# One narrow-head attention routine for five sublayers of a four-layer decoder, and a different order of the first loads

## The chip, the cores and the metric

The kernel runs on the 8 cores of one Trainium2 chip (two dies, cores 0 to 3 and 4 to 7). Every core runs the same program on its own data and they exchange nothing. The metric is device time in microseconds (us) of the slowest core. Engines: TensorE (PE), VectorE (DVE), ScalarE (ACT), GpSimd (POOL), SyncE (SP, which issues the DMAs here).

## The reference

A decoder of four layers on x of 4 x 512 x 128 with a context of 4 x 77 x 128. Each layer is self-attention, cross-attention to the context and a feed-forward block, twelve sublayers in all, and each is `x = x + f(layernorm(x))`. Five of them have 16 heads of 8 features:

- sublayer 0: causal self-attention with rotary embedding;
- sublayers 1, 7 and 10: cross-attention to the 77 context rows, `softmax(q k^T / sqrt(8)) v`, then an output projection;
- sublayer 9: self-attention with `lambda * gauss(i - j)` added to the scores.

The others are a random-feature attention (3), a cross-attention with heads of 64 (4), a talking-heads attention with a top-64 selection (6) and four mixtures of experts (2, 5, 8, 11). All arithmetic is float32.

## The kernel before

Two cores share one batch row. Sublayers 0 to 8 are computed for all 512 tokens (NT = 4 tiles of 128) on both; in sublayer 9 each core goes over to its own 256 tokens (`core.mine`, OWN = 2 tiles), and 10 and 11 work on these. `build` (L2359 on) loads the input, runs the twelve sublayers in order, each as its own block that ends with a barrier of all engines (`end_pass`, L154 to L158), and stores the result. The order inside a sublayer is written out by hand, one in-order list for each engine, with semaphore waits between them. SP has one task in a sublayer, `prefetch` (L144 to L152): it issues the load of the next sublayer's weights into the other half of the arena.

**The start** (L2379 to L2395). SP issues x, the constants, bias rows, `spread_all` (340 KB, used by the cross-attentions), the context and the expert indices, then the weights of sublayer 0 in two parts, of which the second holds the `stack` matrices. It then waits for all six of the first loads, and the other engines wait for SP at the block's end.

**Layer norm** (`Norm`). DVE makes the statistics of each tile, POOL the power -1/2 (L233), DVE normalises (L200), PE first runs two warm-up products (L239) and then transposes the tiles (L243), and ACT copies the result out as `xnT` (L253).

**`self_attention`** (sublayers 0 and 9) treats four heads as one stack, so there are NSTACK = 4 stacks. Q and K are split in a high and a low part of the fast float32r kind (L363, L370). A product with a 0/1 matrix `stack` (L384, L389, 128 rows deep) lays four heads out in groups of 32 rows, and ACT and DVE copy them to KS and QS (L623, L626, L698). `score` (L472 to L479) makes scores with queries on partitions, DVE takes the extreme value of each head (L719, L723), and `shift_queries` (L496, L501) puts that value as one more row beside the queries (copied to QM by ACT at L638). `scores_T` (L520 to L526) makes the scores again with keys on partitions, already shifted, so that ACT's exponential (L648) gives the transposed softmax. `weigh` (L539) multiplies it with values, one column of ones among them: four products with 32 output columns each, in the four column groups of the array. ACT copies the result (L656), `turn_sums` (L551) turns it back, and DVE divides (L736, L738). At the end PE turns the outputs (L589), ACT copies them (L671), PE projects (L593) and DVE adds to x (L760). In sublayer 0 ACT waits for the second part of the weights (L605) and copies `stack` (L606) before it copies `xnT`.

**`cross_attention`** with dh = 8 (sublayers 1, 7, 10) goes unit by unit, a unit being one query tile with eight heads: 8 units, or 4 in sublayer 10. POOL masks K for each head (L900). PE makes float32 scores of 8 x 77 (L969), DVE takes the maximum and subtracts it (L1106, L1110), ACT takes the exponential (L1060), PE turns it in five pieces (L978), ACT and DVE copy these (L1050, L1119), PE weighs (L994, ten products), DVE divides (L1132, L1136), and each finished tile is turned, projected and added on its own (L1007, L1016, L1017, L1100). V is first spread over the rows of these pieces (L931, L1084).

Of the kernel before, what the change touches and what calls it, by code (L numbers as in the profile page):

```python
# [13 lines left out]
F32 = mybir.dt.float32  # L14
F32R = mybir.dt.float32r
# [5 lines left out]
P = 128  # L21
# [8 lines left out]
SC = 77  # L30
E = 8
# [19 lines left out]

CONST, NCONST = columns(("ident", P), ("head8", NH), ("head64", NH), ("expert_no", E), ("minus_half", NT), ("minus_one", 2), ("later", 8), ("own", SHARE), ("stack_of", 4), ("shift_row", 4))

STACK, ROLES, SHIFT_ROW = 4, 4, 24
NSTACK = NH // STACK
ROPE, NROPE = columns(("cos", S), ("sin", S), ("wq_swapped", D), ("wk_swapped", D), ("causal", P), ("causalT", P), ("stack", NSTACK * 4 * P))
PRIOR, NPRIOR = columns(("gauss", OWN * S), ("gaussT", NT * OWN * P), ("lam", 1), ("stack", NSTACK * 4 * P))
ATT8, NATT8 = columns(("wq", D), ("wk", D), ("wv", D), ("wo", D), ("bq", 1), ("bk", 1), ("bv", 1))
# [9 lines left out]
SELF_ROPE = {**ATT8, **{k: (c + NATT8, n) for k, (c, n) in ROPE.items()}}  # L68
SELF_PRIOR = {**ATT8, **{k: (c + NATT8, n) for k, (c, n) in PRIOR.items()}}
ARENA = max(NATT8 + NROPE, NATT8 + NPRIOR, NFAVOR, NATT64, NTALK, NFF0, NFF1, NFF2, NFF3)  # L70
# [5 lines left out]
WIDTHS = [NATT8 + NROPE, NATT8, NFF0, NFAVOR, NATT64, NFF1, NTALK, NATT8, NFF2, NATT8 + NPRIOR, NATT8, NFF3]  # L76

HALF = NH // 2  # L80
NSPREAD = -(-HALF * SC // P)
SPREAD, NALLSPREAD = columns(("rows", NSPREAD * P), ("heads", NSPREAD * HALF))
# [28 lines left out]
class Step:  # L111
# [164 lines left out]
def self_attention(core, index, pieces, rows, rope):  # L276
# [4 lines left out]
    nq = NT if rope else OWN  # L281
    NQ = nq * P
    NC = NT if rope else NT // 2
    HR = ROLES * dh
    SHIFT = SHIFT_ROW
    UNITS = [(t, c) for t in reversed(range(NT)) for c in range(t + 1)] if rope else [(t, g) for t in range(nq) for g in range(STACK)]
# [3 lines left out]
    WARM_OPEN = (2, 2) if rope else (1, 0)  # L290
# [6 lines left out]
    def pieces_of(c):  # L297

        if rope:
            return [(c, c * P, NQ - c * P, c * P)]  # L300
# [2300 lines left out]
```

## Time and profile before

| | |
|---|---|
| three timed runs, median (lowest to highest) | 1091.89 us (1091.07 to 1094.32) |
| the profiled execution, its own time | 1091.24 us |
| its span, slowest core (core 4) | 1088.8 us |
| spans of the eight cores | 1059.2 to 1088.8 us |
| PE busy on core 4 | 932.5 us (86%) |
| DVE, ACT, POOL busy on core 4 | 678.0, 424.8, 330.8 us |
| mean granted clock, core 4, as a share of 2.4 GHz | 0.879 |

Between the profiled execution's own time and its span lie 2.4 us. Busy shares are averages over twelve sublayers with different limits, so the stages have to be read one by one: SP's timeline gives their borders, since it issues one DMA at the start of each sublayer.

### The profile page before, as it was taken

What the parts mean: (1) busy time and instruction counts of PE and PEld (TensorE: products, weight loads), DVE (VectorE), ACT (ScalarE), POOL (GpSimd) and SP (SyncE); (2) the same over time, 40 slices, a digit from 0 to 9 for tenths busy, and PEclk for the clock granted to TensorE, in tenths of its full rate; (3) what the DMA queues carried; (4) which work ended last, traced back from release to release, by engine and by line L of the source; (5) the groups of instructions that cost most, each with busy time, mean ns of one, the idle gap of its engine ahead of it and who ended that gap; (6) DMA issues with size and microseconds to landing.
All of it is one profiled execution on the core that took longest, in us unless ns stands there. A gap on an engine that the chain in (4) does not pass through costs nothing. (4 is left out here: it accounts for less than half of the span.)

```text
span 1088.8 us, 16631 instructions; the slowest of 8 cores (1059.2 to 1088.8 us)
## 1 busy us (share of the span) xinstructions
PE 932.5 (86%) x5322; PEld 726.7 (67%) x5322; DVE 678.0 (62%) x2560; ACT 424.8 (39%) x1000; POOL 330.8 (30%) x582
## 2 busy tenths in 40 slices
PE   5998888889899787787787987899999889979878
PEld 2675667558679565566565766677777668948567
DVE  2643555538422189999999999996770641254254
ACT  2653333323243345444343434333231234464233
POOL 2002042230120116446455455644351221030213
PEclk8998989989999889996898988867557979999878
DMA  4003001040110000000000000000000320000300
GB/s 115 1 2 116 1 22 48 31 154 2 52 61 1 11 1 1 1 1 1 1 1 1 1 2 2 1 1 1 1 2 1 158 87 1 1 10 2 127 5 6
DMA packets 2823, 28.06 MB, mean 26 GB/s; under 512 B 561, under 2 KB 817, under 8 KB 1586
## 3 DMA queue, kind: packets, MB, share of 16 engines
q1 hardware_dynamic: 2738, 27.01, 6.8%
q8 instruction: 43, 0.70, 0.3%
q14 instruction: 42, 0.34, 0.1%
HBM read 26.88 MB, written 0.13 MB: 25 GB/s over the span
## 5 line engine op out<-in xcount | busy, mean ns | idle before, releaser
L2302 DVE MAX8 top<-arena_even 128x8 f32<-128x192 f32 (+30 forms) x473 | 162.7, 384 | 0.0
L2307 DVE MATCH_REPLACE8 arena_even<-top,arena_even 128x264 f32<-128x264 f32 (+46 forms) x409 | 152.8, 379 | 0.0
L2080 PE MATMUL ps_c<-arena_odd 128*128 128x128 f32 (+1 forms) x448 | 90.0, 338 | 18.6 <-ACT AT L2217 11.6
L233 POOL TENSOR_TENSOR ln_rstd<-ln_var,consts 128x1 f32<-128x1 f32 x48 | 25.2, 549 | 237.0 <-DVE ln_var L193 237.0
L2080 PEld LDWEIGHTS ps_c<-arena_odd 128*128 128x128 f32 (+1 forms) x448 | 62.8, 197 | 34.6 <-issue 17.4
L1427 DVE SCALAR_TENSOR_TENSOR X<-ps_y,cw,X 128x128 f32<-128x128 f32 x90 | 25.4, 344 | 83.7 <-PE ps_y L1265 83.7
L2197 ACT ACTIVATE arena_odd<-Dk,nb 128x264 f32<-128x264 f32 (+31 forms) x64 | 36.0, 563 | 99.3 <-POOL Dk L2002 99.1
L2000 POOL TENSOR_SCALAR Dk<-Dt,kth 128x520 f32<-128x520 f32 (+24 forms) x25 | 49.3, 1973 | 71.6 <-DVE kth L2318 71.6
L2009 POOL TENSOR_TENSOR rden<-den,consts 128x1 f32<-128x1 f32 x64 | 35.7, 558 | 104.8 <-ACT arena_odd L2197 90.6
L2058 PE MATMUL ps_m<-arena_even 128*128 128x264 f32 (+55 forms) x112 | 50.9, 544 | 14.2 <-ACT arena_even L2171 14.1
L2002 POOL TENSOR_TENSOR Dk<-Dt,Dk 128x264 f32<-128x264 f32 (+31 forms) x64 | 55.9, 873 | 5.3
L1915 PE MATMUL ps_c<-QB,KT 128*128 128x128 f32 (+1 forms) x288 | 44.0, 316 | 14.5 <-ACT AT L2217 13.6
L2048 PE MATMUL ps_t<-consts,ST 128*128 128x128 f32 (+1 forms) x224 | 45.4, 300 | 8.9 <-ACT ST L1926 8.9
L1250 PE MATMUL ps_a<-x_high,w_high 128*128 128x512 f32 (+1 forms) x98 | 46.9, 478 | 7.1 <-DVE hT L1438 5.7
L648 ACT ACTIVATE PT<-ps_p 128x1024 f32<-128x1024 f32 (+3 forms) x48 | 38.4, 812 | 35.1 <-PE ps_p L526 18.3
L2217 ACT ACTIVATE AT<-ps_c 128x128 f32<-128x128 f32 (+1 forms) x224 | 42.6, 269 | 22.4 <-PE ps_c L2080 22.1
L2000 POOL TENSOR_SCALAR Dk<-Dt,top 128x264 f32<-128x264 f32 (+38 forms) x39 | 40.5, 1039 | 34.4 <-DVE top L2302 33.2
L1915 PEld LDWEIGHTS ps_c<-QB,KT 128*128 128x128 f32 (+1 forms) x288 | 40.4, 215 | 15.0 <-issue 14.9
L1265 PEld LDWEIGHTS ps_y<-arena_even,hT 128*128 128x128 f32 x360 | 46.7, 191 | 4.7 <-DVE hT L1438 0.7
L1265 PE MATMUL ps_y<-arena_even,hT 128*128 128x128 f32 x360 | 47.4, 275 | 0.6 <-DVE hT L1438 0.5
L2048 PEld LDWEIGHTS ps_t<-consts,ST 128*128 128x128 f32 (+1 forms) x224 | 31.8, 170 | 22.5 <-ACT ST L1926 10.9
L1926 ACT ACTIVATE ST<-ps_c 128x1024 f32<-128x1024 f32 (+1 forms) x25 | 25.5, 1021 | 46.6 <-PE ps_c L1915 46.6
(401 smaller groups left out, 2294.9 us busy)
## 6 DMA issues: line engine op xcount, KB each, us to landing
arena_even<-w_dram SPq DMA_DIRECT2D x1, 4180.0 KB, 12.3
arena_odd<-w_dram SPq DMA_DIRECT2D x1, 4100.0 KB, 13.3
arena_odd<-w_dram SPq DMA_DIRECT2D x1, 3460.0 KB, 11.0
arena_even<-w_dram SPq DMA_DIRECT2D x1, 3076.0 KB, 10.5
arena_even<-w_dram SPq DMA_DIRECT2D x1, 2944.0 KB, 10.2
arena_odd<-w_dram SPq DMA_DIRECT2D x1, 2306.0 KB, 8.4
arena_even<-w_dram SPq DMA_DIRECT2D x1, 2057.5 KB, 7.6
arena_even<-w_dram SPq DMA_DIRECT2D x1, 1025.5 KB, 7.7
```

Source lines behind the costliest of these rows:

```text
L648: act.activation(PT[:, i % 2, 2 * pair:2 * pair + 2, a:b], ps_p[:, 2 * (n % 2):2 * (n % 2) + 2, a:b], ACT.Exp, scale=-1.0).then_inc(exped, 1)
L1250: pe.matmul(bank[:, i % 2, 0:S], high, x_high[:], start=True, stop=False)
L1265: ins = pe.matmul(bank_y(e, t)[:, t * D:(t + 1) * D], hT[:, e % 2, k, t * P:(t + 1) * P], w_up("w2", e, k), start=(k == 0), stop=(k == NK ...
L1915: ins = pe.matmul(bank_s(q, n)[0:r, j // 4, (j % 4) * P:(j % 4 + 1) * P], keys(j, c, r), QB[:, q % 2, j].rearrange("p a s -> p (a s)"), st ...
L2000: chain.done(pool.tensor_scalar(kept_scores, Dt[:, g % NDT, 0:w], kth_score, -BIG, ALU.is_lt, ALU.mult))
L2002: pool.tensor_tensor(kept_scores, Dt[:, g % NDT, 0:w], kept_scores, ALU.add).then_inc(chosen, 1)
L2048: ins = pe.transpose(out, ST[0:r, q % 2, c, k].rearrange("p h r -> p (h r)"), ident[0:r, 0:r])
L2058: pe.matmul(made, st.piece("pre"), S1[:, g % 2, 0:w], start=True, stop=False)
L2080: ins = pe.matmul(ps_c[0:r, n % 2, x * P:(x + 1) * P], A[:, g % 4, cols], post[:, g % 4, :], start=True, stop=True)
L2217: ins = act.activation(AT[0:r, q % 2, c + y, :, k * R:(k + 1) * R], src[0:r, x + y], ACT.Copy)
L2302: dve.max(eight(g, r, half), source(g, r, half)).then_inc(step[g % 2], 1)
L2307: dve.match_replace(source(g, 1, half), eight(g, r, half), source(g, r, half), -BIG).then_inc(step[g % 2], 1)
```

## The change

- `self_attention` becomes `narrow_attention(core, index, pieces, rows, kind, x)` for "rope" (sublayer 0), "prior" (9) and "cross" (1, 7, 10). `cross_attention` stays for sublayer 4.
- The 0/1 matrix becomes one `spread` of 512 columns among the constants (it was 2048 columns among the weights of sublayers 0 and 9). Its products take only the 32 rows of the four heads concerned.
- High and low parts are made straight from the projections with the bias in the same instruction; the maximum replaces the negated minimum.
- For "cross" K is stacked before `xnT` is copied, POOL makes the four head copies of each stack from one copy KU, and the copies of Q's stacks are split between ACT and DVE.
- SP waits for x and the constants alone. Rows, context and indices are issued in the first sublayer's `prefetch`, and `spread_all` is gone (the constants grow from 192 to 704 columns, that is to 352 KB).
- The weights of sublayer 0 are cut at 1536 columns (K, Q, their swapped forms, cos, sin) and the rest (wv, wo, masks).
- POOL waits for the sublayer's weights ahead of the layer norm's powers (it was behind).

```diff
@@ build: the first loads
-                sp.dma_start(core.rows[:], ins["rows"]).then_inc(loaded, 16)
-                sp.dma_start(core.spread_all[:], ins["spread"]).then_inc(loaded, 16)
-                sp.dma_start(core.ctxT[:], ins["ctxT"]).then_inc(loaded, 16)
-                sp.dma_start(core.indices[:].rearrange("p t k -> p (t k)"), ins["indices"]).then_inc(loaded, 16)
-                at = SELF_ROPE["stack"][0]
+                at = ROPE["wv"][0]
-                sp.wait_ge(loaded, 6 * 16)
+                sp.wait_ge(x_loaded, 16)
+                sp.wait_ge(consts_loaded, 16)
@@ prefetch
+            if k == 0:
+                for into, src in core.rest:
+                    sp.dma_start(into, src).then_inc(core.rest_loaded, 16)
...
+            if k == 0:
+                sp.wait_ge(core.rest_loaded, 16 * len(core.rest))
@@ the stack products
-                ins = pe.matmul(bank_stack(i, j), spread[:, j, i, part, :], src[:, i, 0:n], start=(part == 0), stop=(part == 1))
+            pe.matmul(out, spread[rows_of(j), key, 0, :], high[rows_of(j), :], start=True, stop=False)
+            return pe.matmul(out, spread[rows_of(j), key, 1, :], low[rows_of(j), :], start=False, stop=stop)
@@ POOL
+                st.arrive(pool)
                 norm.gpsimd(pool)
-                st.arrive(pool)
-                if rope:
+                if cross:
+                    pool.wait_ge(ku_kept, 1)
+                    pool.wait_ge(norm.xn_ready, nx)
+                    for j in range(NSTACK):
+                        for g in range(STACK):
+                            pool.tensor_scalar(KS[:, j, g, :], KU[:, j, :], stack_of[:, g:g + 1], shift_row[:, g:g + 1],
+                                               ALU.mult, ALU.add).then_inc(k_headed, 1)
+                        if j == 0:
+                            pool.wait_ge(k_headed, STACK)
+                            pool.memset(top[:], 0.0).then_inc(cleared, 1)
...
@@ PE, opening of "cross"
+                    pe.matmul(ps_s[:, 1, 0:SCE], st.piece("wk"), core.ctxT[:], start=True, stop=True).then_inc(k_made, 1)
+                    values()
+                    norm.tensor(pe, ps_m, ps_p[:, 3, :])
+                    pe.wait_ge(spread_kept, 1)
+                    pe.wait_ge(k_low, 1)
+                    for j in range(NSTACK):
+                        stack_product(pe, ps_p[:, j, 0:SCE], j, 1, high_k, low_k).then_inc(k_stacked, 1)
+                    pe.wait_ge(norm.xnT_ready, 1)
+                    pe.matmul(ps_s[:, 0, 0:NQ], st.piece("wq"), norm.xnT[:], start=True, stop=True).then_inc(q_made, 1)
+                    pe.wait_ge(ku_kept, 1)
+                    pe.wait_ge(q_low, 1)
+                    for j in range(NSTACK):
+                        stack_product(pe, bank_q(j), j, 0, high_q, low_q).then_inc(q_stacked, 1)
@@ PE, main loop of "cross"
+                if cross:
+                    scores_until(EACH + LEAD)
+                    shift_queries(0)
+                    for j in range(NSTACK):
+                        if j + 1 < NSTACK:
+                            scores_until((j + 2) * EACH + LEAD)
+                            shift_queries(j + 1)
+                        scores_T(j, 0, 0)
+                        if j >= 2:
+                            turn_sums(j - 2)
+                        scores_T(j, 0, 1)
+                        if j >= 1:
+                            weigh(j - 1, 0)
+                    turn_sums(NSTACK - 2)
+                    weigh(NSTACK - 1, 0)
...
@@ weigh: in "cross" the outputs and the turned sums share one bank
-                        pe.wait_ge(sums_kept, j)
+                        pe.wait_ge(o_ready if cross else sums_kept, j)
@@ ACT
-                    act.wait_ge(core.stack_loaded, 16)
-                act.activation(spread[:].rearrange("p j i a n -> p (j i a n)"), st.piece("stack"), ACT.Copy).then_inc(stack_kept, 1)
+                if cross:
+                    act.wait_ge(k_made, 1)
+                    high_k_of(ps_s[:, 1, 0:SCE])
+                    act.wait_ge(k_stacked, NSTACK)
+                    act.activation(KU[:], ps_p[:, :, 0:SCE], ACT.Copy).then_inc(ku_kept, 1)
                 norm.scalar(act, ps_m)
...
+                if cross:
+                    for j in (0, 2):
+                        act.wait_ge(q_stacked, j + 1)
+                        act.activation(QS[:, j, :], bank_q(j), ACT.Copy).then_inc(stacked_a, 1)
+                    act.wait_ge(cleared, 3)
+                    act.wait_ge(v_made, 1)
+                    act.activation(VA[:, 0, :, 0:dh], ps_o[0:KR, 0:D].rearrange("p (h d) -> p h d", h=NH), ACT.Copy).then_inc(v_ready, 1)
@@ DVE
+                if cross:
+                    for j in (1, 3):
+                        dve.wait_ge(q_stacked, j + 1)
+                        dve.tensor_copy(QS[:, j, :], bank_q(j)).then_inc(stacked_v, 1)
```

## Rows read from the trace of the kernel before

**Rows 1.** Spans of all cores: us, mean granted TensorE clock.
```profile
core 3: 1073.0 us, clock 0.895
core 4: 1088.8 us, clock 0.879
```

**Rows 2.** Timeline of SP, core 4: start us, us, instruction; one L152 starts each sublayer.
```profile
7.79 0.33 SPq L152 DMA_DIRECT2D arena_odd<-w_dram  x1
...
846.64 0.33 SPq L152 DMA_DIRECT2D arena_even<-w_dram  x1
...
1025.05 0.33 SPq L152 DMA_DIRECT2D arena_odd<-w_dram  x1
```

**Rows 3.** DMA of the first 30 us: GB/s in 40 equal slices, of 0.75 us each.
```profile
GB/s 0 0 106 341 113 192 158 119 296 385 306 317 284 317 328 350 290 200 58 0 0 0 0 0 0 0 0 0 0 0 0 0 0 0 0 0 0 0 0 0
```

**Rows 4.** Timeline of sublayer 0's opening (in brackets: idle before, and its releaser).
```profile
11.01 0.31 ACT L603 ACTIVATE causalr<-arena_even 128x128 fp32r<-128x128 f32 x1 [1.53 <-DMA arena_even<-w_dram]
...
13.90 1.91 ACT L606 ACTIVATE spread<-arena_even 128x2048 fp32r<-128x2048 f32 x1 [2.38 <-DMA arena_even<-w_dram]
15.72 0.58 ACT L253 ACTIVATE xnT<-ps_m 128x512 f32<-128x512 f32 x1
...
16.44 6.73 PE L442 MATMUL ps_p<-xnT,arena_even 128*128 128x512 f32 x8 [3.77 <-ACT xnT L253]
...
24.70 0.69 DVE L686 TENSOR_TENSOR QT<-QT,rot 128x512 f32<-128x512 f32 x1
```

**Rows 5.** Windows of core 4: us, busy of PE, PEld, DVE, ACT, POOL, clock, DMA share, GB/s.
```profile
16.44:30.26 13.82, 13.45 (x35) 6.78 (x35) 6.28 (x9) 3.91 (x7) 3.28 (x3) 0.78 0.00 0
103.96:135.12 31.16, 27.05 (x172) 21.88 (x172) 19.22 (x43) 10.32 (x20) 0.00 (x0) 1.00 0.00 1
300.00:304.00 4.00, 2.40 (x6) 1.62 (x7) 3.02 (x10) 1.43 (x3) 1.70 (x2) 0.81 0.91 365
```

**Rows 6.** Timeline of sublayer 1: opening, first maximum, last addition.
```profile
97.58 4.94 POOL L900 TENSOR_SCALAR KM<-KT,consts 128x77 f32<-128x77 f32 x16
...
100.81 0.60 ACT L253 ACTIVATE xnT<-ps_t 128x512 f32<-128x512 f32 x1 [4.29 <-PE ps_t L243]
...
102.16 1.02 PE L938 MATMUL ps_s<-xnT,arena_odd 128*128 128x512 f32 x2
...
105.30 0.80 DVE L1106 TENSOR_REDUCE mx<-ps_s 128x8 f32<-128x616 f32 x1 [1.72 <-PE ps_s L969]
...
135.12 0.29 DVE L1100 TENSOR_TENSOR X<-ps_o,X 128x128 f32<-128x128 f32 x1 [1.69 <-PE ps_o L1017]
```

**Rows 7.** Timeline of sublayer 0: the operations that the cross-attentions take over.
```profile
39.24 1.05 PE L501 MATMUL ps_m<-consts,low 128*128 128x128 f32 x8
...
43.35 1.02 ACT L648 ACTIVATE PT<-ps_p 128x1024 f32<-128x1024 f32 x1 [0.35 <-PE ps_p L523]
...
58.61 1.07 PE L539 MATMUL ps_o<-PT,VA 128*32 128x512 f32 x8
...
88.33 0.60 ACT L656 ACTIVATE OU<-ps_o 128x512 f32<-128x512 f32 x1 [0.55 <-PE ps_o L539]
...
89.96 0.29 DVE L738 TENSOR_TENSOR O<-ps_m,rden 128x128 f32<-128x128 f32 x1
...
92.85 0.69 DVE L760 TENSOR_TENSOR X<-ps_s,X 128x512 f32<-128x512 f32 x1 [2.59 <-PE ps_s L593]
```

**Rows 8.** Timeline of PE around a switch out of the column groups.
```profile
63.43 0.85 PE L539 MATMUL ps_o<-PT,VA 128*32 128x384 f32 x8
64.21 0.50 PE L496 MATMUL ps_m<-high,spread 128*128 128x512 f32 x1
64.55 0.40 PE L496 MATMUL ps_m<-low_part,spread 128*128 128x512 f32 x1
```

**Rows 9.** Timeline of sublayer 10: transposed input, last addition.
```profile
1028.81 0.38 ACT L253 ACTIVATE xnT<-ps_t 128x256 f32<-128x256 f32 x1 [2.29 <-PE ps_t L243]
...
1049.06 0.29 DVE L1100 TENSOR_TENSOR mine<-ps_o,mine 128x128 f32<-128x128 f32 x1 [2.45 <-PE ps_o L1017]
```

More of the change, by code:

```diff
@@ L74 @@
                       ("x3_bo", D), ("f3_br", E))
[L76 to L82, printed above, removed]
+WIDTHS = [NROPE, NATT8, NFF0, NFAVOR, NATT64, NFF1, NTALK, NATT8, NFF2, NPRIOR, NATT8, NFF3]
 class Core:
@@ L273, in own_tiles, with narrow_attention @@
                                         ALU.mult, ALU.add))
[L276 removed]
+def narrow_attention(core, index, pieces, rows, kind, x):
     nc = core.nc
@@ L447, in _ @@
-                if rows["bv"]:
-                    pe.matmul(ps_o[:].rearrange("p (t d) -> p t d", t=NT), core.ones[:, :],
-                              core.row(rows["bv"]).unsqueeze(1).to_broadcast([1, NT, D]), start=True, stop=False)
-                for t in range(NT):
-                    ins = pe.matmul(ps_o[:, t * P:(t + 1) * P], norm.xnT[:, t * P:(t + 1) * P], st.piece("wv"),
-                                    start=rows["bv"] is None,
-                                    stop=rows["bv"] is None or t == NT - 1)
@@ L454, in _, with values @@
-                ins.then_inc(v_made, 1)
-                for i in (1, 0):
-                    for _ in range(WARM_OPEN[1 - i]):
-                        pe.matmul(ps_s[:, 0, :], ident, st.w[:, 0:S], start=True, stop=True)
-                    stack(pe, i, 0)
-                for i in (1, 0):
-                    stack(pe, i, 1)
+                def values():
+                    source = core.ctxT if cross else norm.xnT
+                    if rope:
+                        pe.wait_ge(core.late_loaded, 16)
+                    n = 1 if cross else NT
+                    if rows["bv"]:
+                        pe.matmul(ps_o[0:KR, 0:n * D].rearrange("p (t d) -> p t d", t=n), core.ones[:, 0:KR],
+                                  core.row(rows["bv"]).unsqueeze(1).to_broadcast([1, n, D]), start=True, stop=False)
+                    for t in range(n):
+                        ins = pe.matmul(ps_o[0:KR, t * D:(t + 1) * D], source[:, t * KR:(t + 1) * KR], st.piece("wv"),
+                                        start=rows["bv"] is None, stop=rows["bv"] is None or t == n - 1)
+                    ins.then_inc(v_made, 1)
@@ L628, in _ @@
[L628 to L638 removed]
+                        act.activation(KS[:, j, :, g, :], by_tile(bank_k(j)), ACT.Identity,
+                                       bias=shift_row[:, g:g + 1], scale=stack_of[:, g:g + 1])
@@ L675, in _, with low_of @@
                 chain = Chain(dve, dve_done)
-                norm.vector(dve, chain)
+                if cross:
+                    st.arrive(dve)
+                def low_of(low, made, high, ready, name):
+                    bias = 0.0 if rope else st.piece(name)
+                    dve.scalar_tensor_tensor(low[:], made, bias, high[:].bitcast(F32), ALU.add, ALU.subtract).then_inc(ready, 1)
+                norm.statistics(dve, chain, x)
+                if cross:
+                    dve.wait_ge(k_high, 1)
+                    low_of(low_k, ps_s[:, 1, 0:SCE], high_k, k_low, "bk")
@@ L745, in _ @@
                         join(u - 1)
-                    if u == 2:
+                    if u == 2 and not cross:
                         dve.wait_ge(v_made, 1)
```

513 lines of the change are left out of this document (282 added, 231 removed).

## The prediction

> **What bounds the kernel now.** The cores first: core 4 is the slowest with 1088.8 us, at a lower clock than core 3 with 1073.0 us [rows 1]. Then SP's timeline for the borders: sublayer 0 begins at 7.8 us, 7 at 846.6 and 10 at 1025.1 [rows 2]. Nothing overlaps across a border, so what one sublayer gains or loses shifts all that follows, and each can be costed alone. The opening of sublayer 0 is bound by loads and by ACT's order: ACT first copies the `stack` matrices that land at 13.9 us, only then `xnT` at 15.72, and PE stands idle for 3.77 us ahead of its first product with it [rows 4]. After that wait TensorE runs at a mean clock of 0.78, part of the time at 1.2 and part at 2.4 GHz [rows 5]. The main loop of the old cross-attention in sublayer 1 keeps PE busy for 27.05 of 31.16 us at the full clock [rows 5].
>
> **The start, sublayer 0.** Before, 740 KB (x 256, constants 96, `spread_all` 340, the rest 48) had to land ahead of the first work, at 7.8 us, and the slices show only 113 to 192 GB/s in the middle of that time, 300 and more later [rows 3]. Now it is 608 KB (x 256, constants 352) in long rows. At 300 GB/s from 1.7 us that is 3.7 us, and 1.4 us lie between the last of the old bytes (about 6.0) and the end of SP's wait: 5.1 to 5.3. At the old mean rate it would be 6.8. I take 5.5, so 2.3 us earlier. The small loads are issued behind it and hide behind sublayer 0; nothing there reads them. The page "DMA: Bandwidth & Descriptors" of the Trainium skill (Specifications) asks for at least 512 B per transfer for the full rate; the low slices in rows 3, where context and indices run, agree with it.
>
> POOL now waits for the sublayer's weights before the first power. These landed at 11.0 [rows 4] with 1765 KB issued up to them; now it is 1376 KB. The same slices, counted to 1376 KB, give 7.8 plus 2.0 us to the semaphore; at 300 GB/s it is 8.0. I take 9.0. Four powers and normalisations at 0.52 us each, the last transposition and the copy make `xnT` ready at about 12.3, and the K product starts at 12.4 where it started at 16.44 [rows 4]: 4.0 us. The warm-up products are short ahead of it, so I expect the full clock for the eight products, which were at the lower one (6.73 us for eight [rows 4], half of that at the full clock). The chain to the rotated queries then takes 6.3 us instead of 9.0: another 2.7. The mask copies on ACT (0.3 us each) fall into its wait for the rotated keys. **Sum: -6.7 us**, bounds -4.0 (still low) and -8.0.
>
> **Products over 32 rows.** A switch between row or column groups and the full array has a price. Behind `weigh`, which uses the column groups, the next product starts 0.08 us before the end of the last and takes 0.50 us [rows 8], where like products follow each other at 0.23 to 0.34 us with 0.40. So a switch costs 0.1 to 0.2 us. Each shift in sublayers 0 and 9 gets one on PE's full list: four times 0.2 in each, of which some lies in waits. I take +0.8 and +0.6 us, bounds 0 and 2.0 each. The page "TensorEngine Tiling (Array Packing)" of the Trainium skill (Key Properties) says that a change of the tiling mode drains the engine, which speaks against this change; rows 8 agree. Against that, products of different stacks use different rows and may overlap, as the eight of `weigh` do: 8 x 512 columns in 0.99 us [rows 7].
>
> **Sublayers 1 and 7.** The transposed tiles are there at 100.8, as before. Then:
> - Eight K products of 78 columns (0.11 each), ACT's copy KU (0.5): 102.8. Only now is `xnT` copied (0.60): 103.4, was 101.4 [rows 6].
> - Q product 1.02 [rows 6], ACT's high part and DVE's low part 0.69 each, as DVE over 512 columns [rows 4]: 105.9. Eight products at 0.23 for Q's stacks: 107.9. DVE's copy of stack 3: 108.7. The first maximum starts there; before it started at 105.30 [rows 6]. So the first maximum is 3.4 us later.
> - A maximum over 4 x 77 takes 0.48 us by the old one of 8 x 77 (0.80 [rows 6]) less half its columns, 16 in all at 0.40 us apart. DVE loses its 8 subtractions and half of the PSUM copies. But PE issues six scores, the shift (0.46) and the turned maxima (1.05 [rows 7]) before more scores, so the two engines alternate: first shifted queries at 113.0 (copy 0.60, as ACT's of 512 columns [rows 7]), the second at 115.9, two exponentials (1.02 each [rows 7]), first `weigh` ended at 121.0.
> - From then on a chain through one PSUM bank sets the pace: from ACT's copy of the sums to DVE's product 1.92 us (88.33 to 90.25), then `weigh` 1.07 [rows 7], with handovers 3.1 us a stack. The `weigh` of stacks 1 to 3 end at 125.9, 129.0 and 132.1.
> - The end is one long tail where there was one for each tile: from ACT's copy to the end of the addition 5.2 us in sublayer 0 (88.33 to 93.54 [rows 7]) and 0.3 for switches around the bias product: 137.7 against 135.4 [rows 6], +2.3. If the stacked products overlap by pairs it is +1.4, if fully +0.9; with switches of 0.3 us it is +3.4. By the weighing products [rows 7] I take the pairs: **+1.4**, and by the same steps **+1.2** in sublayer 7.
>
> GpSimd's sixteen head copies (0.31 each, from 4.94 for 16 [rows 6]) start at 102.8 instead of 97.6, with a clearing of 0.95 between them; they end at 108.9 and hide, since ACT needs them (through the clearing of VA) only at 110.
>
> **Sublayer 10** has half the queries, so that the fixed parts weigh more: head copies until 1036.4, VA cleared 1037.3, and ACT stands at its copy of VA until then, although the first shift is ready at 1036.4; this costs 1.0 us. The same chain with 0.38 for the copies, 0.60 for an exponential and 0.64 for `weigh` ends at 1051.8 to 1052.1 against 1049.35 [rows 9]. **+2.4**, bounds +1.6 and +3.6.
>
> **Sum.** -6.7 + 0.8 + 0.6 + 1.4 + 1.2 + 2.4 = -0.3 us, on the profiled execution's 1091.24 us: 1090.9. The median lies 0.65 above that execution: **1091.6**. Ends of all terms together: -7.1 (-8.0 and +0.9 in the crosses) and +10.2. A measurement of this kernel can tell 0.3%, 3.3 us, from no change.
>
> **Rivals.**
> - *The slowest core comes out otherwise.* Core 4 is 15.8 us behind the second slowest at nearly the same work [rows 1]. If its low stretches in the talking-heads sublayer depend on when it starts, and the start moves, the slowest is like core 3: 1073.0 - 0.3 + 2.4 = 1075. For it: such a gap has no other source in the rows. Against: the three timed runs lie within 3.3 us of each other. Chance 0.2.
> - *The clock falls in the new cross-attentions* (slower). PE had 27 of 31 us of work there; the new chain has about 22 of 33. Where PE was busy for 2.40 of 4 us, the clock went to 0.81 [rows 5]. At the lower level a stack's chain loses 0.9 us on `weigh` (8 x 512 columns at half rate) and an estimated 0.4 on the turn, 1.3 us; for half of the three sublayers, with the tails, I take 2.5 us each: 1091.6 + 7.5 = 1099. [...] With it goes the lower clock left in sublayer 0's opening (+2.7). Against: the old loop's sparse tail kept its clock. Chance 0.22.
> - *Every switch counts.* Two for each of the 20 shifts and some 15 in the openings, 55 in all, of which my sum has about 25 on the path: 30 more at 0.2 us make 1091.6 + 6 = 1098. For it: the 0.50 us of rows 8 in place of 0.40. Against: ACT and DVE, not PE, are waited for at most shifts. Chance 0.05.
> - *Everything overlaps:* stacked products at full overlap, switches hidden, loads at full rate: 1091.6 - 6.5 = 1085. Chance 0.12.
> - *The early start does not come*, because the weights land no sooner (all eight cores load at once) and POOL now waits for them: the opening gains 3 instead of 6.7, 1095. Chance 0.06.
>
> **Numbers.** My forecast has 0.35, of which 0.20 within 0.3%, 0.08 faster and 0.07 slower (its own width is +-4.5 us). Faster by over 0.3%: 0.20 + 0.12 + 0.08 = 0.40. Slower: 0.07 + 0.18 of the clock rival's 0.22 + 0.05 for the switches + 0.02 of the weights' 0.06: 0.32. Within: 0.20 + 0.04 + 0.04 = 0.28. The range reaches from 1075 to 1100; most of what is left out is a still faster slowest core.
>
> **What would show it.** SP's first L152-like issue at about 5.5 us; the K product at 12.4 at full clock; sublayer 1 longer by 1.4 us with its first maximum 2.5 to 3.4 us later than before, in spite of fewer DVE operations; a `weigh` every 3.1 us; sublayer 10 longer by 2 to 3 us; ACT waiting for POOL there. Cross-attentions shorter than before, or a clock below 1.00 in their loops, would prove the costing wrong, and a start of core 4's sublayer 7 far from 846.6 - 4 = 842 would put the result outside my sum: then the talking-heads sublayer ahead of it has changed.

## The result and the profile after

The changed kernel is slower: 1133.01 us median (1126.01 to 1161.65, four runs) against 1093.11 us for the kernel before, run beside it. The ratio is 1.036, with a 95% interval of 1.031 to 1.041, some 40 us. Runs disturbed on one die are left out of every ratio, and a kernel with too few others has none.

First the cores of the profiled execution (1126.01 us), then SP's timeline of core 4:

```profile
core 3: 1113.5 us, clock 0.854
core 4: 1124.5 us, clock 0.841
...
core 7: 1103.0 us, clock 0.863
```

```profile
6.49 0.31 SPq L149 DMA_DIRECT2D rows<-rows_dram  x1
...
851.10 0.33 SPq L152 DMA_DIRECT2D arena_even<-w_dram  x1
...
1048.77 0.33 SPq L152 DMA_DIRECT2D arena_odd<-w_dram  x1
```

All eight cores are longer, and every core's clock is at most 0.863; core 4 had 0.879 before [rows 1]. Sublayer 0 begins 1.3 us sooner, but sublayer 7 begins 4.5 us later and 10 begins 23.7 us later than before [rows 2]. The windows of core 4 from border to border, sublayers 0, 1, 7, 9 and 10 (us, busy time of PE, PEld, DVE, ACT, POOL, granted clock, DMA share, GB/s), say where; sublayer 0's starts at SP's load for sublayer 1. After the change:

```profile
7.71:97.24 89.53, 80.58 (x432) 50.38 (x430) 38.31 (x78) 41.89 (x69) 6.34 (x8) 0.89 0.04 10
97.24:148.38 51.14, 40.66 (x168) 23.10 (x168) 14.84 (x45) 16.89 (x26) 10.07 (x23) 0.73 0.17 62
851.10:901.64 50.54, 40.08 (x168) 22.90 (x168) 14.85 (x45) 16.89 (x26) 10.07 (x23) 0.72 0.21 85
970.39:1048.77 78.38, 70.35 (x436) 49.14 (x436) 31.01 (x98) 35.46 (x51) 9.49 (x11) 0.84 0.02 5
1048.77:1085.70 36.93, 29.85 (x126) 19.21 (x126) 8.74 (x29) 11.15 (x26) 8.61 (x21) 0.50 0.25 97
```

The same windows of the kernel before:

```profile
7.79:94.42 86.63, 76.16 (x432) 49.48 (x432) 39.41 (x87) 44.51 (x69) 6.34 (x8) 0.96 0.06 21
94.42:136.69 42.27, 35.77 (x200) 27.01 (x200) 23.69 (x66) 12.21 (x24) 7.20 (x21) 0.90 0.20 75
846.64:886.98 40.34, 34.28 (x200) 26.37 (x200) 23.71 (x66) 12.21 (x24) 7.19 (x21) 0.95 0.26 107
955.71:1025.05 69.34, 60.28 (x436) 43.88 (x436) 30.57 (x98) 37.24 (x53) 9.45 (x11) 0.98 0.02 5
1025.05:1050.20 25.15, 20.67 (x110) 15.84 (x110) 12.67 (x36) 6.51 (x14) 6.18 (x19) 0.84 0.36 142
```

Two things are to be seen. The cross-attentions did lose DVE work, as the change says (23.69 to 14.84 us in sublayer 1), and PE has fewer instructions there (168 for 200), yet PE is busy longer and its clock is lower. And sublayer 9, where PE has 436 matmuls as before (some of them now over 32 rows), is 9 us longer with 10 us more PE time. Sublayer 10 runs at 0.50 from end to end on this core.

One profiled core is not enough: sublayer 6, which no edit here touches, takes anything from 449 to 490 us on a core over the kernels of this study, and picks which core is slowest. So the edited sublayers are compared as means over the eight cores of a profiled execution (from SP's timelines, us):

| kernel | first work | end of 0 | 1 | 7 | 9 | 10 and 11 | 6 (range) | ratio |
|---|---|---|---|---|---|---|---|---|
| before | 8.1 | 95.3 | 42.0 | 41.5 | 69.1 | 62.2 | 457 to 490 | 1 |
| after | 6.2 | 97.7 | 51.8 | 49.4 | 75.3 | 72.2 | 466 to 480 | 1.036 |
| e1 before, 32 rows | 8.0 | 102.8 | 43.3 | 41.0 | 73.5 | 61.4 | 450 to 490 | 1.005 |
| e2 after, 128 rows | 6.1 | 89.8 | 48.0 | 48.7 | 70.1 | 69.5 | 464 to 487 | 1.015 |
| e3 after, old cross | 5.9 | 96.1 | 43.6 | 41.1 | 75.3 | 61.6 | 451 to 484 | none |
| e4 after, both | 5.8 | 90.4 | 43.1 | 41.8 | 70.5 | 62.4 | 457 to 487 | 0.990 |
| e5 as e2, PE filled | 6.7 | 90.1 | 45.6 | 45.8 | 69.3 | 69.3 | 457 to 488 | 1.010 |
| e6 before, 64 rows | 8.0 | 98.2 | 44.3 | 40.9 | 73.5 | 61.4 | 462 to 490 | none |
| e7 before, 32 in shifts | 8.1 | 96.4 | 43.3 | 41.5 | 70.1 | 62.2 | 449 to 477 | 1.011 |
| e8 before, early start | 4.6 | 94.0 | 42.1 | 40.9 | 69.2 | 62.2 | 449 to 490 | 0.991 |
| e9 as e1, one extra | 8.1 | 99.8 | 43.3 | 41.3 | 72.2 | 62.1 | 461 to 480 | none |
| e10 as e1, two extra | 8.0 | 98.4 | 42.4 | 41.4 | 72.3 | 61.9 | 462 to 478 | none |
| e11 after, PE filled | 6.0 | 96.0 | 49.5 | 47.8 | 73.0 | 75.0 | 457 to 477 | none |
| e12 as e4, POOL first | 6.0 | 87.0 | 41.9 | 42.4 | 71.0 | 62.3 | 457 to 481 | 0.992 |

The intervals of the ratios reach 0.005 to 0.008 to either side and stand with each experiment. From before to after the mean end goes from 1066.7 to 1107.7 us: +2.4 to the end of 0, +9.8, +7.9, +6.2 and +10.0 in the others edited, +4.6 in sublayer 6, whose spread holds that, and 0.1 in the rest.

### The profile page after: what moved, and what is told of

It is laid out like the page before. It is cut to its first block and busy times, and to the rows that moved or that the text cites. A ratio compares the mean times of both kernels' runs of the same rounds, so it can differ in the third digit from the quotient of the medians.

```text
span 1124.5 us, 16478 instructions; the slowest of 8 cores (1103.0 to 1124.5 us)
## 1 busy us (share of the span) xinstructions
PE 960.6 (85%) x5274; PEld 724.1 (64%) x5274; DVE 657.0 (58%) x2511; ACT 435.4 (39%) x1014; POOL 339.9 (30%) x588
## 5 line engine op out<-in xcount | busy, mean ns | idle before, releaser
L2210 PEld LDWEIGHTS ps_c<-arena_odd 128*128 128x128 f32 (+1 forms) x448 | 61.4, 193 | 34.4 <-issue 16.8
L753 ACT ACTIVATE PT<-ps_p 128x1024 f32<-128x1024 f32 (+5 forms) x72 | 58.6, 833 | 40.0 <-PE ps_p L589 20.2
L2130 POOL TENSOR_SCALAR Dk<-Dt,kth 128x520 f32<-128x520 f32 (+24 forms) x25 | 49.4, 1976 | 71.7 <-DVE kth L2448 71.7
L583 PE MATMUL ps_p<-QM,KS 128*128 128x256 f32 (+5 forms) x176 | 48.2, 365 | 1.2 <-ACT QM L743 0.9
## 6 DMA issues: line engine op xcount, KB each, us to landing
arena_even<-w_dram SPq DMA_DIRECT2D x1, 4180.0 KB, 12.4
```

The lines of the kernel that those rows point to most:

```text
L583: ins = pe.matmul(bank, keys, QM[:, j % 2, q0:q0 + nn], start=True, stop=cross)
L753: act.activation(PT[:, i % 2, 2 * pair:2 * pair + 2, a:b], ps_p[0:KR, 2 * (n % 2):2 * (n % 2) + 2, a:b], ACT.Exp, scale=scale).then_inc(ex ...
L2130: chain.done(pool.tensor_scalar(kept_scores, Dt[:, g % NDT, 0:w], kth_score, -BIG, ALU.is_lt, ALU.mult))
L2210: ins = pe.matmul(ps_c[0:r, n % 2, x * P:(x + 1) * P], A[:, g % 4, cols], post[:, g % 4, :], start=True, stop=True)
```

## Experiments

The theories: **T1**, the products that build the stacked heads, now over 32 of the array's 128 rows, bring TensorE's clock down. **T2**, it falls because PE waits more in the new openings and chains, and the rows are harmless. **T3**, the cross-attentions cost more by the length of their chain, whatever the clock.

**e1: the narrow products alone, in the kernel before.**

```diff
-                ins = pe.matmul(bank_stack(i, j), spread[:, j, i, part, :], src[:, i, 0:n], ...)
+                ins = pe.matmul(bank_stack(i, j), spread[32 * j:32 * j + 32, j, i, part, :], src[32 * j:32 * j + 32, i, 0:n], ...)
```

The same in the copy of stack 0 and in the shifts.

> The kernel before, with the products that build the stacked heads in sublayers 0 and 9 over the 32 rows that hold data instead of all 128. Theory 1 (these narrow products make TensorE's granted clock fall): sublayer 9 (69.3 us before, 78.4 after) takes 75 to 80 us with a clock near 0.84 there, sublayer 0 (86.6, 90.8) 89 to 91, and the total is 1.005 to 1.015 times the kernel before. Theory 2 (the clock falls because the new openings and chains leave PE idle, the row count is harmless): both sublayers keep their length within 1 us and their clock within 0.02, total 0.998 to 1.002.

Ratio 1.005 (1.0005 to 1.010). Sublayer 9 takes 73.5 for 69.1 us and sublayer 0 ends 7.5 us later, both beyond anything that T2 allows. T1 gave sublayer 9 more (75 to 80 us) and sublayer 0 less (89 to 91, for 94.8). Its total fits the ratio, but that is luck: the two sublayers alone are 11.9 us longer, and the mean span of the eight cores over the runs behind the ratio is 1084.2 us against 1071.6, where the ratio, which goes by the slowest core, says 5 to 6. Windows on core 4, of 4 us each, from 8 us behind sublayer 9's border: the kernel before,

```profile
963.70:967.70 4.00, 3.21 (x17) 2.30 (x16) 2.03 (x4) 2.27 (x5) 2.69 (x3) 1.00 0.00 0
967.70:971.70 4.00, 3.28 (x14) 2.17 (x14) 3.47 (x10) 4.00 (x8) 0.49 (x1) 1.00 0.00 0
971.70:975.70 4.00, 3.38 (x13) 1.80 (x12) 3.78 (x13) 4.00 (x8) 1.89 (x1) 1.00 0.00 0
```

and with 32 rows, from the same distance:

```profile
973.30:977.30 4.00, 2.70 (x16) 1.64 (x14) 2.02 (x4) 2.07 (x4) 2.67 (x3) 1.00 0.00 0
977.30:981.30 4.00, 3.42 (x8) 1.91 (x9) 2.61 (x7) 4.00 (x7) 0.30 (x1) 0.54 0.00 0
981.30:985.30 4.00, 3.78 (x8) 1.98 (x8) 1.92 (x5) 4.00 (x8) 2.06 (x1) 0.50 0.00 0
```

The narrow products lie in the first window, and the clock falls behind them. In this opening they take no more time than the wide ones: at full clock two of different stacks run side by side, so that PE is done sooner (2.70 for 3.21 us busy) and then waits. That leaves two readings, the rows themselves or the gap that the quicker products leave; e9 and e10 are about this.

**e2: the changed kernel with its stacked products over 128 rows.**

```diff
-            pe.matmul(out, spread[rows_of(j), key, 0, :], high[rows_of(j), :], start=True, stop=False)
+            pe.matmul(out, spread[:, j, key, 0, :], high[:, :], start=True, stop=False)
```

ACT makes the four masked matrices with four operations (2.54 us) where one took 0.61.

> The changed kernel, with the products that build the stacked heads over all 128 rows again, in all five narrow attentions (the spread matrices are masked per stack by four ACT operations). Theory 1 (narrow products bring the clock down): sublayers 0 and 9 return to about 84 and 70 us with a clock of 0.96 to 1.00, sublayers 1 and 7 fall from 51 to about 44 us, sublayer 10 from 37 to 28, total about 1.00 times the kernel before. Theory 2 (idle PE in the new openings): every sublayer stays within 1.5 us of the changed kernel, total 1.03 to 1.04. In between: only 0 and 9 return, total 1.02.

Ratio 1.015 (1.008 to 1.023): about half of the 40 us comes back. Sublayer 0 recovers wholly (7.9 us) and 9 but for 1 us (5.2; clock 0.99 on six of eight cores), as T1 says. Sublayer 9 holds a second thing, which the narrow products do not explain: 4 to 8 us behind its border, ahead of the stacked products, the clock falls on three of the eight cores of the changed kernel (core 4 is one of them), and on two of e2, three of e3, two of e4, one of e11 and four of e12. It does so on no core of e5, of the kernel before, or of its variants e1 and e6 to e10. So it comes with the changed kernel's opening of this sublayer, on some cores only, and why is open. On the cores without it sublayer 9 takes 73.7 us in the changed kernel and 69.3 in e2: the narrow products cost 4.4 us there, as in e1. Sublayers 1, 7 and 10 with 11 recover only 3.8, 0.7 and 2.6 us, less than T1 gave; nearest is the reading in between, that only 0 and 9 return. The longer masking on ACT stands at the head of their openings, so this understates the rows there by up to 2 us.

**e3 and e4: the old cross-attention back in 1, 7 and 10,** with 32 and with 128 rows in sublayers 0 and 9. The old spreading matrix is loaded at the start of each of the three.

```diff
-    1: lambda c, i: narrow_attention(c, i, ATT8, {"bv": "x0_bv", "bo": "x0_bo"}, "cross", c.X),
+    1: lambda c, i: cross_attention(c, i, ATT8, {"bv": "x0_bv", "bo": "x0_bo"}, 8, c.X),
```

> The changed kernel, with the old cross-attention in sublayers 1, 7 and 10 (its spreading matrix is loaded at the start of each of them). It prices the cross part by itself. If the cross part costs 9 + 10 + 12 us as the borders of the traces say, this takes about 31 us less than the changed kernel: ratio about 1.008 to 1.012 to the kernel before, left over from sublayers 0 and 9. If the low clock in sublayers 0 and 9 belonged to what stands before them (the cross-attention's aftermath) the ratio is 0.995 to 1.00.

> The changed kernel with the old cross-attention and with the stack products over all 128 rows: what is left of the change is the early start with x and the constants first, the new order of the products in sublayers 0 and 9, and the POOL's earlier wait. Theory 1: sublayers 0 and 9 keep a clock of 0.96 to 1.00; sublayer 0 ends 3 to 6 us sooner than in the kernel before; total 0.993 to 0.998. Theory 2: sublayer 9 stays near 78 us, total 1.005 to 1.012.

In e3 the three sublayers are back at the old lengths within the spread, 27.1 us less than after, and sublayers 0 and 9 stay at the changed kernel's lengths: their low clock is their own, no aftermath of the crosses. e4, the change without its cross-attentions and without its narrow products, has **0.990 (0.985 to 0.996)**. Sublayer 0 ends at 90.4 instead of 95.3 us, T1's 3 to 6, but 1, 7 and 9 take 1.1, 0.3 and 1.4 us more, so that the edited sublayers give 2 us together. Over the four runs behind the ratio the mean span of the eight cores is 1069.0 us, against 1071.6 in the kernel before. So the ratio, which goes by the slowest core, says more than these 2 to 3 us; that e4 is faster by 10 us is not shown.

**e5: as e2, with PE's idle time filled in the crosses.** Two products over 128 rows and 512 columns, which nobody reads, behind the Q product, four in the tail.

```diff
+                    fill(ps_s[:, 1, :], 2)
                     pe.wait_ge(ku_kept, 1)
...
                             weigh(j - 1, 0)
+                    fill(ps_m[:], 1)
                     turn_sums(NSTACK - 2)
+                    fill(ps_m[:], 1)
                     weigh(NSTACK - 1, 0)
+                    fill(ps_m[:], 1)
```

The fourth stands ahead of the wait for `o_ready`.

> The changed kernel with the stack products over all 128 rows, and in the three cross-attentions with six extra full-size products whose result nobody reads: two while PE waits for the queries' high and low parts, four in the tail after the weighing products. They leave the chain of waits as it is and only fill PE's idle time. With 128 rows alone, sublayers 1, 7 and 10 with 11 took 48, 49 and 69.7 us at clocks 0.76 to 0.88, 0.76 and 0.71. If the low clock there comes from PE's idle or light stretches (theory 2 for the rest of the cost): the clock rises to 0.85 to 0.95, sublayers 1 and 7 take 43.5 to 46 us, the total falls by 5 to 12 us against the 128-row kernel, ratio 1.003 to 1.010. If it is the chain (theory 3): lengths within 1 us of the 128-row kernel or up to 2 us longer, ratio 1.013 to 1.020.

Ratio 1.010 (1.004 to 1.017). More work makes sublayers 1 and 7 shorter, by 2.4 and 2.9 us, and their clock goes from 0.79 to 0.92 in the mean: T2 holds for a part of what the rows left. The self-attentions of both kernels already have such products in their openings (four in sublayer 0, one in 9; their arithmetic is not used); the new cross-attentions have none. Sublayer 10 gains nothing, since its own opening was still at 0.50 and the two extra products took 3.6 us there. Sublayers 1 and 7 of core 6:

```profile
90.49:135.89 45.40, 38.88 (x180) 22.58 (x180) 14.64 (x45) 18.70 (x29) 10.07 (x23) 0.92 0.23 70
826.74:870.65 43.91, 36.52 (x180) 20.73 (x180) 14.65 (x45) 18.81 (x29) 10.07 (x23) 0.99 0.26 98
```

The second is the nearest there is to the new cross-attention at full clock, 43.91 us with the extra products in it, against 40.34 at 0.95 before. So up to 3.6 us in a full-size cross remain for T3.

**e6: 64 rows, in the kernel before.** The slices of e1 with `64 * (j // 2)` and 64 rows.

> The kernel before with the stack products of sublayers 0 and 9 over 64 rows (the 32 that hold data and 32 beside them). With 32 rows, sublayer 9 took 73.5 us instead of 69.1 and sublayer 0 94.8 instead of 87.1. If the effect grows with the rows left idle: about 71 and 90 us, clocks between. If it is a step that any narrowing brings: 73.5 and 94.8. If 64 rows are enough: 69.1 and 87.1.

Sublayer 9 takes 73.5 us, as with 32 rows: there half the rows already bring the full fall. Sublayer 0 ends at 98.2, between 95.3 and 102.8, and its clock does not fall behind the stacked products on any core, so its 2.8 us are spent at the full clock (the table with e10). Two runs, no interval.

**e7: 32 rows in the shifts alone.**

```diff
-                        pe.matmul(ps_m[:, 0:NQ], spread[:, j, 0, part, :], src[:, 0, 0:NQ], start=(part == 0), stop=False)
+                        pe.matmul(ps_m[:, 0:NQ], spread[32 * j:32 * j + 32, j, 0, part, :], src[32 * j:32 * j + 32, 0, 0:NQ], start=(part == 0), stop=False)
```

> The kernel before with 32 rows only in the products that open each stack's query transposition (8 of the 26 in sublayer 9, as in sublayer 0), the products that build the stacks over 128 rows. If the clock falls by what the opening does (the building products): both sublayers keep 87.1 and 69.1 us. If the later ones count as well: sublayer 9 takes 71 to 73.5, sublayer 0 90 to 95.

In the profiled execution sublayer 0 ends 1.1 us later and 9 takes 1.0 us more. In sublayer 9 the clock falls around the first shift on two of eight cores (71.5 us), and the others take 69.5 to 69.8. But the ratio, 1.011 (1.006 to 1.016), says more than these 2 us, and it is no matter of the slowest core alone: over the seven runs behind it the mean span of the eight cores is 1079.2 us, against 1070.3 in the kernel before. The profiled execution was the quickest of ten (1087.82 us) and its mean span is 1070.9. So how much the shifts cost in the usual run, and how much of e1 is theirs, stays open; the products that build the stacks were not narrowed by themselves.

**e8: the early start alone.** `rows`, `spread_all`, `ctxT` and `indices` are issued in sublayer 0, ahead of the next weights; only x and the constants (96 KB here) are waited for.

> The kernel before with the early start alone: x and the constants are loaded before the first work, the four other loads are issued behind it. The prediction priced this at 2.3 us from the loads; the POOL wait and the full clock in sublayer 0 are other parts. If the loads are what holds the start: the first barrier 2 us sooner, 5.5 instead of 7.8 us, total 2 us less, ratio 0.998. If the start is held by something else (the changed kernel's first barrier came at 6.2 to 8.7 us by core): within 0.5 us, ratio 0.999 to 1.001.

First work 3.5 us sooner, at 4.6, more than the 2 expected. But sublayer 0 ends only 1.3 us sooner, since its `xnT` still waited on ACT for the `stack` matrices [rows 4]: the K product starts at 15.4 to 17.8 us over the cores. The gain is turned into a wait. The ratio 0.991 (0.984 to 0.999) again says more than the sublayers, which give 1.8 us together; the mean span of the eight cores over its runs is 1069.8 us against 1070.3.

**e9 and e10: as e1, with one and with two full-size products** behind the narrow ones that open sublayers 0 and 9.

```diff
                 for i in (1, 0):
                     stack(pe, i, 1)
+                for _ in range(2):
+                    pe.matmul(ps_s[:, 0, :], ident, st.w[:, 0:S], start=True, stop=True)
```

> The kernel before with 32-row stack products, and one extra full-size product (128 rows, 512 columns, nobody reads it) right behind the eight pairs that open sublayers 0 and 9, where PE then waits for VectorE. With 32 rows alone the stack products of sublayer 9 took 1.5 us instead of 2.4 and the wait behind them 1.37 us instead of 0.79, then the clock was 0.50 for 14 us. If the fall comes from the gap that the shorter products leave: the clock stays 1.00 and sublayer 9 takes 69.1 to 69.6 us, sublayer 0 87 to 89. If the narrow products themselves are what counts as too little work, whatever stands behind them: sublayer 9 stays at 73 to 74.5 us, sublayer 0 at 94 to 96.

> As the run with one extra product, with two. If the gap is the cause and one is too little: sublayer 9 at 69.5 to 70.5 us (the second product delays the first scores by at most 0.9 us) with clock 1.00. If narrow products count whatever stands behind them: 74 to 75.5 us.

Windows of core 4 with two, from the narrow products on:

```profile
956.65:960.65 4.00, 4.00 (x19) 2.31 (x18) 2.01 (x4) 2.07 (x4) 2.67 (x3) 1.00 0.00 0
960.65:964.65 4.00, 3.29 (x12) 1.76 (x11) 2.96 (x8) 4.00 (x7) 0.31 (x1) 1.00 0.00 0
964.65:968.65 4.00, 3.25 (x10) 1.49 (x9) 3.61 (x12) 4.00 (x8) 2.07 (x1) 0.90 0.00 0
968.65:972.65 4.00, 4.00 (x16) 3.37 (x16) 2.01 (x6) 1.82 (x4) 0.00 (x0) 0.50 0.00 0
```

The clock still falls, some 7 us later than in e1, behind the narrow products of stacks 2 and 3. In these first three windows PE is busy for 10.54 of 12 us, where the kernel before had 9.87 and kept the full clock. All of that surplus lies in the first window, though: in the two up to the fall PE was busy 6.54 us, against 6.66 before. So sublayer 9 does not tell the rows from what PE's busy time was just ahead of the fall. Its lengths (72.2 and 72.3 us) lie between the two readings, with one product nearer to the rows' and with two midway.

Sublayer 0 does tell more. It is counted here from the start of its K product, so that the loads drop out (means over eight cores; second column: cores whose mean clock is below 1.00 in the stretch from 8 to 40 us behind that start):

| kernel | K product to end of 0, us | cores with a fall |
|---|---|---|
| before | 77.6 | 0 |
| e7, 32 rows in the shifts | 78.8 | 0 |
| e6, 64 rows | 80.5 | 0 |
| e10, 32 rows, two extra | 80.8 | 0 |
| e9, 32 rows, one extra | 82.2 | 6 |
| e1, 32 rows | 85.4 | 8 |
| e11, changed kernel, filled | 82.9 | 5 |
| after | 84.1 | 8 |
| e2, changed kernel, 128 rows | 76.9 | 0 |

With two extra products the clock does not fall on any core, with all stacked products still over 32 rows. So in sublayer 0 the row count by itself does not bring the clock down. The time in which PE stands idle behind the quicker products has a part in it: with that time filled, the fall is gone. The two cores of e9 that keep the full clock take 79.7 and 79.9 us: of e1's 7.8 us some 5.6 go with the low clock, and some 2.2 stay at the full one. (e10 is longer than these two, as its extra products put the first score off by 1.2 us against e1.) A part of the 2.2 us are switches between narrow and full-width products. PE in e10, at the full clock:

```profile
36.81 0.39 PE L476 MATMUL ps_s<-KS,QS 128*128 128x512 f32 x1
37.12 0.49 PE L384 MATMUL ps_p<-high,spread 32*128 32x512 f32 x1
...
38.25 0.50 PE L476 MATMUL ps_s<-KS,QS 128*128 128x512 f32 x1
```

and the same in the kernel before, a score, four products that build stacks and the next score:

```profile
33.27 0.40 PE L474 MATMUL ps_s<-KS,QS 128*128 128x512 f32 x1
33.50 0.39 PE L384 MATMUL ps_p<-high,spread 128*128 128x512 f32 x1
...
34.42 0.40 PE L474 MATMUL ps_s<-KS,QS 128*128 128x512 f32 x1
```

From score to score there are 1.44 us for 1.15: 0.3 us for one group of narrow products, in and out. These two kernels and e11 ran on a chip where sublayers 2, 3, 4, 5 and 8 took 6 to 9 us more together than in all other profiles, so only their edited sublayers are compared.

**e11: the changed kernel, 32 rows kept, PE filled:** one extra product in the openings of sublayers 0 and 9, the four in the crosses' tails.

> The changed kernel with its 32-row products, one extra full-size product behind the opening stack products of sublayers 0 and 9, and four in the tail of each cross-attention (none in their opening). It asks whether idle PE explains the low clock of the changed kernel without touching the narrow products. If it does: sublayer 9 back from 75.3 to 69.5 to 70.5 us, sublayer 0 from 90.3 to 83 to 86, sublayers 1 and 7 from 51.8 and 49.4 to 46 to 48, total ratio 1.005 to 1.015. If the narrow products decide: sublayers 0 and 9 within 1.5 us of the changed kernel, 1 and 7 2 us shorter by the tail alone, ratio 1.025 to 1.035.

Sublayer 9 comes down by 2.3 us, 0 by 1.7, 1 and 7 by 2.3 and 1.6, and 10 with 11 goes up by 2.8; 1127.53 against 1101.10 us median. Sublayer 9 ends between the two readings once more, and 0 in the mean on the side of the narrow products. But that mean hides two kinds of cores: on three of eight the clock does not fall behind the stacked products, and the sublayer takes 78.0 to 79.3 us from its K product, against 82.6 to 86.9 on the others. Filling with one product works on some cores and not on others.

**e12: as e4, with POOL's norm ahead of its wait for the weights.**

```diff
-                st.arrive(pool)
                 norm.gpsimd(pool)
+                st.arrive(pool)
```

> The changed kernel with the old cross-attention, stack products over 128 rows, and in sublayers 0 and 9 POOL's norm ahead of its wait for the sublayer's weights (the order that the kernel before had). In the changed kernel POOL begins the norm at 9.96 us, released by the load of the weights, though the variances are ready at 7.99; the eight K and Q products begin at 13.67 instead of the predicted 12.4. If that wait is what the start loses: POOL begins by 8.2 us, the products begin at 11.5 to 12.3, sublayer 0 takes 81 to 82 us instead of 83.4, and the total is 0.985 to 0.994 times the kernel before (0.9904 was measured with the wait first). If the products then wait for the weights or xnT comes no sooner: begin still 13 to 14 and nothing gained.

First POOL and PE in sublayer 0 of the changed kernel, core 4 (in brackets: idle before, and its releaser):

```profile
9.96 2.10 POOL L235 TENSOR_TENSOR ln_rstd<-ln_var,consts 128x1 f32<-128x1 f32 x4 [9.52 <-DMA arena_even<-w_dram]
...
13.67 5.22 PE L485 MATMUL ps_p<-xnT,arena_even 128*128 128x512 f32 x8 [0.62 <-ACT xnT L255]
```

and in e12:

```profile
7.49 2.10 POOL L242 TENSOR_TENSOR ln_rstd<-ln_var,consts 128x1 f32<-128x1 f32 x4 [7.06 <-DVE ln_var L202]
...
11.99 3.67 PE L492 MATMUL ps_p<-xnT,arena_even 128*128 128x512 f32 x8 [0.58 <-ACT xnT L262]
```

The releaser changes from the load to DVE. The products start 1.7 us sooner and all eight run at the full clock, on every core, where six of eight cores of the changed kernel had 5.2 to 6.4 us for them. Sublayer 0 ends at 87.0 us, 3.4 sooner than in e4, more than expected, because the clock comes on top of the wait. The ratio is 0.992 (0.986 to 0.998), and here the rest agrees: the edited sublayers give 5.5 us, and the mean span of the eight cores over the runs is 1068.5 us against 1074.5. So this one is faster than the kernel before, by some 6 us.

## Why the prediction was wrong, point by point

It gave 1091.6 us with a range to 1100, and 1133.01 was measured. By the means over eight cores the miss lies in the three cross-attentions first (+5.0 in the sum, +27.7 measured), then in sublayer 0 with the start (-5.9, +2.4) and in sublayer 9 (+0.6, +6.2). **The step that failed is that the sum prices PE's work in all of them at the full clock**, with the lower level left to a rival of chance 0.22. The mean clock of the eight cores was 0.71 in sublayer 1 (0.91 before), 0.75 in 7 (0.92), 0.68 in 10 with 11 (0.80), 0.89 in 9 (0.99) and 0.90 in 0 (0.97). Term by term:

- **"A switch costs 0.1 to 0.2 us ... I take +0.8 and +0.6 us, bounds 0 and 2.0 each". This term failed.** e2 shows what the narrow products cost: 7.9 us in sublayer 0 and 5.2 in 9; e1 finds 7.5 and 4.4 from the other side. Most of it is the lower clock in the full-width products behind them. The switches were undercounted too: the term has one for each of four shifts, but the groups that build the stacks have their 0.3 us as well, and sublayer 0 costs some 2.2 us more even at the full clock. Neither bound reached the whole, because no row of before shows a row-narrow product, and the rows taken for it (rows 8) only speak of handover.
- **The stacked products in the crosses.** The prediction took overlap by pairs. All four pairs ran together, in a little under 0.8 us in all (PE in sublayer 1 of the changed kernel):

```profile
107.46 0.52 PE L373 MATMUL ps_p<-high_q,spread 32*128 32x512 f32 x4 [1.74 <-DVE low_q L786]
107.77 0.44 PE L374 MATMUL ps_p<-low_q,spread 32*128 32x512 f32 x4
```

  The page "TensorEngine Tiling (Array Packing)" of the Trainium skill (Key Properties) says that different tiles of the array work in parallel, and the trace agrees. The first maximum came 12.4 us after the border, 1.5 later than before and not 3.4. So the opening's chain was over-priced. What this speed cost behind it was not priced.
- **The clock rival named the mechanism, and failed in its place and price.** It had 2.5 us a cross and left sublayers 0 and 9 out but for 2.7 us of opening. Core 4 lost 8.9, 10.2 and 11.8 us in sublayers 1, 7 and 10, at clocks of 0.73, 0.72 and 0.50, and the narrow products cost 4 to 8 us in each of sublayers 0 and 9. Its sign was rows 5, PE busy for 2.40 of 4 us, set beside some 22 of 33 us for the new chain as a whole. The sparse stretch lay in the opening: ahead of the fall in sublayer 1 PE was busy for 2.42 of 6 us, at full clock until the last few tenths, while ACT and DVE made Q's high and low parts.

```profile
103.24:105.24 2.00, 0.89 (x10) 0.42 (x8) 0.00 (x0) 0.92 (x2) 1.08 (x3) 1.00 0.93 295
105.24:107.24 2.00, 0.48 (x2) 0.00 (x0) 0.67 (x1) 0.69 (x1) 1.84 (x4) 1.00 0.96 406
107.24:109.24 2.00, 1.05 (x9) 0.67 (x10) 1.07 (x3) 1.04 (x2) 2.00 (x6) 0.93 0.55 234
```

  Behind it the clock was at the lower level with PE busy 3.33 to 4.00 of 4 us:

```profile
109.24:113.24 4.00, 3.33 (x8) 1.80 (x7) 2.90 (x7) 0.32 (x2) 3.05 (x9) 0.50 0.02 4
113.24:117.24 4.00, 3.60 (x13) 2.79 (x12) 1.00 (x3) 0.60 (x1) 0.00 (x0) 0.50 0.00 0
117.24:121.24 4.00, 4.00 (x14) 2.91 (x14) 0.73 (x2) 0.60 (x1) 0.00 (x0) 0.50 0.00 0
```

  At the lower level the busy time itself swells, so a high busy share is no sign of health. The turned maxima (L560) took 2.08 us for the 1.05 of rows 7.
- **Sublayers 1 and 7, "+1.4" and "+1.2"**: +9.8 and +7.9 in the mean. The pace held: `weigh` at full clock came every 3.2 us, predicted 3.1:

```profile
131.66 1.06 PE L602 MATMUL ps_o<-PT,VA 77*32 77x512 f32 x8 [0.30 <-ACT PT L753]
...
134.85 1.06 PE L602 MATMUL ps_o<-PT,VA 77*32 77x512 f32 x8 [0.32 <-DVE O L868]
...
138.05 1.07 PE L602 MATMUL ps_o<-PT,VA 77*32 77x512 f32 x8 [0.77 <-DVE O L868]
```

  The single long tail then ran at 1.2 GHz: the bias and output products take 2.07 us each there. Of sublayer 1's 9.8 us, 3.8 go with the rows (e2), 2.4 more with filling (e5) and 3.6 stay, chain and what is left of the low clock. That last share was not split further, so how much the longer chain costs by itself (T3) is not shown.
- **Sublayer 10, "+2.4", bounds 1.6 and 3.6**: 36.93 for 25.15 us. Its fixed parts do weigh more, and all of them ran at the lower level on core 4. Of the term, 2.6 us go with the rows (e2, with 11); the rest was not split.
- **The start, "-6.7"**: first work at 6.49 us on core 4 (6.2 in the mean), predicted 5.5; POOL released at 9.96, predicted 9.0; K product at 13.67, predicted 12.4, and at the full clock on two of eight cores only. With 128 rows sublayer 0 ends 5.5 us sooner (e2), or 4.9 (e4): the term was right in kind and 1.2 to 1.8 too large. The POOL wait that it named is worth 3.4 us (e12).
- **"Ends of all terms together: -7.1"** does not follow from its own bounds. With full overlap the crosses still cost about 0.9, 0.7 (an estimate, by the step from 1.4 to 1.2) and 1.6 us, so the low end is -4.8. Nothing measured hangs on it.
- **The slowest core**: sublayer 7 of core 4 began at 851.10, not 842. Sublayer 6 took 480.3 for 489.8 us on this core and more on others. Over eight cores it is 471.7 against 467.1: a spread, not a shift.

## What to carry to other kernels

Price a narrow product by what stands behind it, not by its own time: 32 rows for 128 cost 12 to 13 us in two sublayers, most of it by the lower clock in full-width products that nobody had edited, some of it in switches at the full clock. Where zeros fill the unused rows anyway, as the masked matrices did here, the full-width form is the cheaper one when it stands in an opening. Look at how long PE stands idle in an opening before a chain is moved there: the new cross-attentions had PE busy for 2.42 of 6 us, and two extra products in that place with four in the tail made sublayers 1 and 7 2.4 and 2.9 us shorter. And an engine that prepares the first work must not wait for the weights before it: that one line was worth 3.4 us, and an early start whose consumer still waits for something else gave 1.3 of 3.5.

## What was not expected of the hardware

- In sublayer 9 products over 32 or 64 rows are followed by a fall of the granted clock from 2.4 to 1.2 GHz on every core (e1, e6), where the same products over 128 rows in the same place are not (0.54 and 0.50 against 1.00 in the windows of core 4). In sublayer 0 it is so with 32 rows (eight of eight cores in e1) and not with 64 (none in e6), nor with 32 rows and two extra full-size products behind them (none in e10).
- One and the same program has cores that fall and cores that do not: in e12 the clock falls in the opening of sublayer 9 on four of eight cores, in e11 behind the stacked products of sublayer 0 on five.
- Four products on four different groups of 32 rows, 512 columns each, finish in 0.52 us together, where one takes 0.39 to 0.50.
- Within one profiled execution (e8), sublayer 6 takes 449 to 490 us from core to core, and the longer times go with the lower mean clocks (0.91 to 0.82). The slowest core of eight carries this into every total, so that differences of under 1% are better read from the edited sublayers and from the mean span of all cores over many runs. One profiled execution can mislead as well: e7's was the quickest of ten.
